# A gated scan with a binary feed-forward layer: half of a weight load on another queue, and a new order on every engine

**Profiler page.** The page is one execution under the profiler, slowest core; times in us unless marked ns, Lnnn a source line. Parts: engine busy times, 40 slices in busy tenths (PEclk is TensorE's granted clock), DMA queues, the critical chain, the costliest instruction groups (busy, mean ns, idle before and its releaser), DMA issues.

```text
span 70.5 us, 1322 instructions
## 1 busy us (share of the span) xinstructions
PE 63.5 (90%) x384; PEld 55.5 (79%) x384; DVE 56.4 (80%) x156; ACT 52.8 (75%) x111; POOL 21.3 (30%) x43
## 2 busy tenths in 40 slices
PE   4991799999999999999999999999999999999700
PEld 4990599988764788789879878988989998999600
DVE  0073993898999999999999999999999569327960
ACT  5123495999999999889999999889959432996400
POOL 5053146000000350380000708800166101935740
PEclk9999999999999999999999999999999999999999
DMA  0889996000000000000000000000000400002543
GB/s 0 216 225 304 335 335 182 7 0 0 0 9 0 5 5 0 0 0 0 0 0 0 0 0 9 0 0 0 0 0 0 149 0 9 0 0 73 155 122 102
DMA packets 7046, 3.95 MB, mean 56 GB/s; under 512 B 768, under 2 KB 6784, under 8 KB 7040
## 3 DMA queue, kind: packets, MB, share of 16 engines
q1 hardware_dynamic: 6752, 3.87, 18.5%
q10 hardware_dynamic: 288, 0.00, 0.2%
HBM read 2.82 MB, written 1.05 MB: 55 GB/s over the span
## 4 chain that ended last, share of the span: by engine, by line
PE 80%; DMA 5%; DVE 3%; SPq 2%; POOL 2%; issue 2%; ACT 1%; POOLq 1%; DVEq 0%
PE rows L662 18%; PE rows L629 10%; PE wide L647 5%; PE wide L645 5%; DMA win_sb<-in_W_inT 5%; PE wide L614 5%; PE wide L602 4%; PE wide L573 4%; PE wide L605 4%; PE wide L571 4%; PE wide L601 4%; PE wide L570 4%; PE wide L582 3%; PE turn L637 3%; PE wide L584 2%; PE wide L590 2%
## 5 line engine op out<-in xcount | busy, mean ns | idle before, releaser
L662 PE MATMUL rows<-bw2T,hid 128*128 128x128 f32 x128 | 15.2, 275 | 0.0
L662 PEld LDWEIGHTS rows<-bw2T,hid 128*128 128x128 f32 x128 | 14.9, 192 | 0.2
L381 ACT ACTIVATE hid<-wide,b_sb,alpha 128x512 f32<-128x512 f32 x16 | 11.4, 780 | 3.0 <-PE wide L647 3.0
L831 DVE TENSOR_TENSOR_SCAN s<-lam,s 128x512 f32<-128x512 f32 x8 | 9.5, 1210 | 0.0
L301 POOL TENSOR_TENSOR rstd<-mv,minus_half 128x2 f32<-128x2 f32 (+2 forms) x7 | 5.8, 827 | 12.3 <-DVE mv L902 12.3
L296 POOL TENSOR_TENSOR rstd<-mv,minus_half 128x4 f32<-128x4 f32 x4 | 4.7, 1186 | 14.3 <-DVE mv L855 14.3
L629 PEld LDWEIGHTS rows<-wout_sb,z 128*128 128x128 f32 x64 | 7.7, 191 | 0.9 <-issue 0.7
L629 PE MATMUL rows<-wout_sb,z 128*128 128x128 f32 x64 | 7.9, 276 | 0.0
L645 PE MATMUL wide<-x1T_hi,sign 128*128 128x512 f32 x16 | 6.7, 421 | 0.0
L291 POOL TENSOR_TENSOR rms_inv<-meansq,minus_half 128x4 f32<-128x4 f32 (+1 forms) x5 | 4.8, 964 | 5.4 <-DVE meansq L762 5.0
L647 PE MATMUL wide<-x1T_lo,sign 128*128 128x512 f32 x16 | 6.3, 396 | 0.0
(11 more groups left out here) (87 smaller groups left out, 145.5 us busy)
## 6 DMA issues: line engine op xcount, KB each, us to landing
x_sb<-in_x SPq DMA_DIRECT2D x3, 256.0 KB, 5.0
w_sb<-in_w SPq DMA_DIRECT2D x2, 256.0 KB, 5.6
out_y<-v SPq DMA_DIRECT2D x2, 256.0 KB, 2.3
out_y<-v SPq DMA_DIRECT2D x3, 128.0 KB, 1.8
x_sb<-in_x SPq DMA_DIRECT2D x2, 128.0 KB, 2.7
win_sb<-in_W_inT SPq DMA_DIRECT2D x2, 128.0 KB, 3.0
wdt_sb<-in_W_dtT SPq DMA_DIRECT2D x1, 256.0 KB, 4.8
w1T_sb<-in_w1T SPq DMA_DIRECT2D x1, 256.0 KB, 5.4
```

Of the source, the lines that this page charges most:

```text
L381: nc.scalar.activation(dst, wide[i % BANKS][:], func, **more).then_inc(chunk_taken, 1)
L662: last = nc.tensor.matmul(dst[:, j - a], hid[:, g % 2, c, j * P:(j + 1) * P], bw2T[:, c], start=(c == 0 and not residual), stop=(c == HC - 1))
L831: nc.vector.tensor_tensor_scan(s[:, g % 2, c], lam[:, g % 2, c], s[:, g % 2, c], 0.0, ALU.mult, ALU.subtract).then_inc(scan_done[g][c], 1)
```

**Timings so far.**

- median of 3: 71.9 us (71.17 to 72.52)
- profiled execution: 72.53 us, span 70.5 us
- TensorE busy from first to last slice: 63.5 us (90%)
- VectorE, ScalarE, GpSimd busy: 56.4, 52.8, 21.3 us
- filler matmuls (L675): 0.98 to 5.51 us
- group 0's row scales complete on GpSimd: 5.83 us
- TensorE busy, 12 to 60 us: 48.0 of 48 us
- VectorE busy, 20 to 50 us: 29.85 of 30 us
- shares of the chain that ended last: TensorE 80%, DMA 5%, VectorE 3%

**Computes.**

```python
# x: (8, 256, 128); inner width 256; hidden width 512
h  = x * rsqrt(mean(x * x, -1) + 1e-5) * w_norm
uv = einsum('bkd,ed->bke', h, W_in)          # W_in (512, 128): u rows, then z rows
u, z = silu(uv[..., :256]), uv[..., 256:]
lam = sigmoid(einsum('bki,ji->bkj', u, W_dt) + b_dt)
s_t = lam_t * s_{t-1} + (1 - lam_t) * u_t    # along the 256 steps of a sequence
y   = einsum('bki,di->bkd', s * silu(z), W_out)
x1  = layernorm(x + (x + y))
hid = gelu(einsum('bsd,hd->bsh', x1, mean(abs(w1), 1) * sign(w1)) + b1)
out = layernorm(x1 + einsum('bsh,dh->bsd', hid, mean(abs(w2), 1) * sign(w2)) + b2)
```

**Patch.** W_in's second half (the z weights) is issued by ScalarE's queue right behind the small w_norm load, and no longer as the fourth load of SyncE's. All four engines have a new order of calls. VectorE scales the rows of group 0 ahead of the low part of the z weights; VectorE takes the sums of squares of groups 2 and 3 and the scaling of group 2 from ScalarE, ScalarE keeps the scaling of group 3; group 0's gate is computed from the plain tiles, so the two copies and two subtractions that split its u are gone; one `lambdas` call goes from ScalarE to VectorE and one `layernorm1` call from VectorE to ScalarE. Later groups keep their work, in another order. The core of the diff:

```diff
-    squares_by_scalar = [2, 3]
-    squares_by_vector = [0, 1]
-    split_gate = {0, 2, 3}
+    squares_by_scalar = []
+    squares_by_vector = [0, 1, 2, 3]
+    split_gate = {2, 3}
     WARM = 10
 
-    offsets = [(1, 0, 0), (1, 2, 0), (1, 3, 0), (2, 1, 0), (2, 2, 0), (2, 2, 1)]
+    offsets = [(1, 0, 0), (1, 1, 0), (1, 2, 0), (1, 3, 0), (2, 1, 0), (2, 2, 0), (2, 2, 1)]
...
             sp.dma_start(x_sb[:, 0, 0:JH], x_dram[0][:, 0:JH]).then_inc(x_in[0], 16)
             sp.dma_start(win_sb[:, 0:INNER], W_inT[:, 0:INNER]).then_inc(win_in[0], 16)
             sp.dma_start(x_sb[:, 0, JH:J], x_dram[0][:, JH:J]).then_inc(x_rest_in, 16)
-            sp.dma_start(win_sb[:, INNER:2 * INNER], W_inT[:, INNER:2 * INNER]).then_inc(win_in[1], 16)
             load_x(1)
             sp.dma_start(wdt_sb[:], W_dtT.rearrange("(c p) n -> p c n", p=P)).then_inc(wdt_in, 16)
             load_x(2)
...
             act.dma_start(wnorm_sb[:], w_norm).then_inc(wnorm_in, 16)
+            act.dma_start(win_sb[:, INNER:2 * INNER], W_inT[:, INNER:2 * INNER]).then_inc(win_in[1], 16)
             act.dma_start(bdt_sb[:], b_dt).then_inc(bdt_in, 16)
             split_in(0)
+            halve_bdt()
             split_in(1)
-            halve_bdt()
             x_high_first(0)
             x_high_first(1)
             split_dt()
-            sums_of_squares(2)
             silu("u", 0, 0)
             silu("u", 0, 1)
+            silu("z", 0, 0)
             sign_w1()
-            silu("z", 0, 0)
-            scale_rows(2)
             sign_w2()
             x_high(1)
             silu("z", 0, 1)
-            x_high(2)
+            gate(0, 1)
+            scale_rows(3)
             gate(0, 0)
-            gate(0, 1)
-            lambdas(0, 0)
-            lambdas(0, 1)
             silu("u", 1, 0)
             silu("u", 1, 1)
+            lambdas(0, 0)
+            silu("z", 1, 0)
+            x_high(2)
+            gate(1, 1)
+            lambdas(1, 1)
+            gate(1, 0)
+            lambdas(1, 0)
...
             turn_x_first(1)
             project_first_high("u", 0, 0)
             project_first_high("u", 1, 0)
+            project_first_high("u", 0, 1)
             project_first_low("u", 0, 0)
-            project_first_high("u", 0, 1)
+            project_first_high("z", 0, 0)
+            project_first_high("u", 1, 1)
+            project_first_high("z", 0, 1)
+            project_first_low("u", 0, 1)
             project_first_low("u", 1, 0)
-            project_first_high("u", 1, 1)
-            project_first_low("u", 0, 1)
-            project_first_high("z", 0, 0)
+            project_first_high("z", 1, 0)
             project_first_low("u", 1, 1)
-            project_first_high("z", 0, 1)
             project_first_low("z", 0, 0)
-            project_first_high("z", 1, 0)
+            project_first_low("z", 1, 0)
+            project_first_high("z", 1, 1)
             project_first_low("z", 0, 1)
-            project_first_high("z", 1, 1)
-            project_first_low("z", 1, 0)
+            project_first_low("z", 1, 1)
+            project_gate(0, 1)
             turn_x(1)
-            project_first_low("z", 1, 1)
-            project_gate_by_parts(0, 0)
-            turn_x(2)
-            project_gate_by_parts(0, 1)
-            spread_scales()
+            project_gate(0, 0)
             project_in("u", 1, 0)
             project_in("u", 1, 1)
+            turn_x(2)
+            project_in("z", 1, 0)
+            project_gate(1, 1)
+            project_gate(1, 0)
             project_in("u", 2, 1)
             project_in("u", 2, 0)
-            project_gate(1, 0)
-            project_gate(1, 1)
             project_out(0)
...
             mean_squares(0, 0, 2)
             mean_squares(0, 2, 4)
             split_in_low(0)
-            split_in_low(1)
             scale_rows(0, 0, 2)
             scale_rows(0, 2, 4)
+            split_in_low(1)
+            x_low_first(0)
             mean_squares(1)
-            x_low_first(0)
             x_low_first(1)
             split_dt_low()
+            mean_squares(2)
+            mean_squares(3)
             scale_rows(1)
-            u_high(0, 0)
-            u_high(0, 1)
-            u_low(0, 0)
-            u_low(0, 1)
+            scale_rows(2)
             sums_of_w2()
+            x_low(1)
             scales_of_w1()
+            lambdas(0, 1)
+            drive(0, 1)
             diagonal_of_sums()
-            x_low(1)
+            scan(0, 1)
+            drive(0, 0)
+            scan(0, 0)
             x_low(2)
-            drive(0, 0)
-            drive(0, 1)
-            scan(0, 0)
-            scan(0, 1)
-            binarise_w2()
             gate_out(0)
...
```

More of the change, by code:

```diff
@@ L28, in gated_scan_then_binary_ffn @@
     assert D == P and GT % SEQ == 0 and TOK % GT == 0
-    steps = [("u", 0, 0), ("u", 0, 1), ("z", 0, 0), ("z", 0, 1), ("l", 0, 0), ("l", 0, 1), ("u", 1, 0), ("u", 1, 1),
[4 rows of a table removed]
+    steps = [("u", 0, 0), ("u", 0, 1), ("z", 0, 0), ("z", 0, 1), ("l", 0, 1), ("l", 0, 0), ("u", 1, 0), ("u", 1, 1),
[4 rows of a table added]
     nth = {step: i for i, step in enumerate(steps)}
@@ L44, in gated_scan_then_binary_ffn @@
     summed = [(3, 2)]
-    rows_order = [("a", 0, 0), ("s", 0, 0), ("s", 1, 0), ("s", 2, 0), ("y", 0, 0), ("s", 3, 0), ("y", 1, 0), ("y", 2,
+    rows_order = [("s", 0, 0), ("s", 1, 0), ("a", 0, 0), ("s", 2, 0), ("y", 0, 0), ("s", 3, 0), ("y", 1, 0), ("y", 2,
                   0), ("y", 2, 1), ("y", 3, 0), ("y", 3, 1), ("y", 3, 2)]
@@ L327, in _ @@
             inverse_deviation1(1)
+            offset1(1)
             inverse_deviation1(2)
@@ L480, in _ @@
             u_high(2, 0)
[L481 to L486, removed]
+            silu("z", 2, 1)
+            silu("z", 2, 0)
+            silu("z", 1, 1)
             gate(2, 1)
-            silu("z", 1, 1)
             x_high(3)
             lambdas(2, 1)
-            silu("z", 1, 0)
             gate(2, 0)
-            silu("z", 3, 0)
+            layernorm1(0, 0)
+            layernorm1(0, 1)
             lambdas(2, 0)
[L495 to L499, removed]
+            silu("u", 3, 1)
             x1_high(0)
-            silu("u", 3, 1)
             silu("u", 3, 0)
             u_high(3, 1)
+            silu("z", 3, 1)
+            silu("z", 3, 0)
             u_high(3, 0)
             nc.scalar.preload_act_table(ACT.Gelu)
+            gelu(0, 2)
+            gelu(0, 3)
             gelu(0, 0)
-            gelu(0, 3)
-            gelu(0, 2)
+            layernorm1(1, 0)
             gate(3, 0)
@@ L511, in _ @@
             lambdas(3, 0)
+            gate(3, 1)
             x1_high(1)
-            gate(3, 1)
             lambdas(3, 1)
@@ L516, in _ @@
             layernorm1(2, 1)
-            gelu(1, 1)
             x1_high(2)
             gelu(1, 2)
+            gelu(1, 1)
+            gelu(1, 3)
             gelu(1, 0)
-            gelu(1, 3)
+            gelu(2, 2)
+            gelu(2, 1)
+            gelu(2, 0)
             gelu(2, 3)
-            gelu(2, 0)
-            gelu(2, 1)
-            gelu(2, 2)
             layernorm1(3, 1)
             x1_high(3)
+            gelu(3, 0)
             gelu(3, 3)
+            gelu(3, 1)
             gelu(3, 2)
-            gelu(3, 1)
-            gelu(3, 0)
             layernorm2(1, 0)
@@ L699, in _ @@
-            project_gate_by_parts(0, 0)
-            turn_x(2)
-            project_gate_by_parts(0, 1)
-            spread_scales()
+            project_gate(0, 0)
             project_in("u", 1, 0)
             project_in("u", 1, 1)
+            turn_x(2)
+            project_in("z", 1, 0)
+            project_gate(1, 1)
+            project_gate(1, 0)
             project_in("u", 2, 1)
             project_in("u", 2, 0)
-            project_gate(1, 0)
-            project_gate(1, 1)
             project_out(0)
+            project_in("z", 2, 1)
@@ L710, in _ @@
+            project_in("z", 2, 0)
+            project_in("z", 1, 1)
             project_gate_by_parts(2, 1)
-            project_in("z", 1, 1)
             turn_x(3)
-            project_in("z", 1, 0)
             project_gate_by_parts(2, 0)
-            project_in("z", 3, 0)
[L716 to L722, removed]
+            project_out(1)
@@ L723, in _ @@
+            project_in("u", 3, 1)
+            turn_x1(0)
+            project_in("u", 3, 0)
+            project_in("z", 3, 1)
+            project_in("z", 3, 0)
+            spread_scales()
+            ffn_in(0, 2)
+            ffn_in(0, 3)
+            ffn_in(0, 0)
             project_out(2)
-            ffn_in(0, 0)
-            ffn_in(0, 3)
-            ffn_in(0, 2)
             project_gate_by_parts(3, 0)
@@ L731, in _ @@
             ffn_out(0, 0)
-            ffn_in(1, 1)
             turn_x1(2)
             ffn_in(1, 2)
+            ffn_in(1, 1)
+            ffn_in(1, 3)
             ffn_in(1, 0)
-            ffn_in(1, 3)
             project_out(3)
+            ffn_in(2, 2)
+            ffn_in(2, 1)
```

(47 more changed lines are left out.)

**After the run.** Run time went up by 0.86%.

The changed kernel takes 72.59 us (median of 20 runs, 71.91 to 73.25) beside 72.1 us (71.17 to 73.04) of the kernel before. The ratio is 1.0086, with a 95% interval of 1.0055 to 1.0118: about 0.6 us slower, where 70.2 us had been forecast. The profiled execution took 72.69 us, its span is 70.7 us (before: 72.53 and 70.5).

A forecast was written before the change was run, and what follows sets the result against it. TensorE was taken to bound the kernel, by its start, pace and work: 71.9 - 1.5 (start) - 0.7 (pace) + 0.5 (plain gate chunks) = 70.2 us, range 68.8 to 71.8.

The forecast's parts named there:

- The start: Group 0's rows scaled before the z weights' low part: first transposes at about 5.9 us, projections as much earlier, 1.5 us gained.
- The pace: 256-column matmuls go from 0.41 to 0.28 us sooner, as the pause before the transposes shrinks: 0 to 1.8 us, counted 0.7.
- The gate: Two of TensorE's gate chunks become plain, about 1.72 us each instead of 1.48 by parts: 0.5 us lost.
- the step that failed by being left out of the sum: VectorE gains 2.4 us of squares and scaling in its idle early stretch, loses 2.15 us of splitting; 20 to 50 us unchanged.
- a TensorE that never waits: TensorE bounds the kernel: never idle from its first transposes at 7.36 us until the tail, with 80% of the chain.
- The tail: The end of the kernel, where TensorE is no longer always busy, was to stay as it was.
- The way to the other side that was named: VectorE's squares wait for the last x load, delay group 1's scaling and starve TensorE: 73.5 us; slower was given 0.12.

**Why the prediction was wrong.**

The forecast was 70.2 us, in three terms: 1.5 us from the earlier start of TensorE, 0.7 us from its higher pace coming sooner, and 0.5 us back for two gate chunks that are no longer split. It came to 72.59 us beside 72.1 us before.

**The main cause of the outcome.** The early load gains, and the new division of work between ScalarE and VectorE, which the forecast had counted as free, costs more than that. The kernel before with the early load alone took 0.9907 of the time before (0.67 us less); with group 0's gate made plain as well 0.9951; with the division of work added to that 1.0130; and the change, which has the new order on top, 1.0086. So the early load brings 0.93%, the plain gate takes 0.44% (not resolved by itself), the division 1.8% (0.8% either way), and the new order gives back 0.44% (0.73% either way, so possibly nothing). That the division costs is shown; its size is less sure: by the medians of all executions it is 1.0%, and by TensorE's rows 1.00 us, 1.4%. In the changed kernel a loss of that size, 1.06 us, stands at a single wait of TensorE, told below. That the division is behind this wait too is inferred from adding it to the old order; the new order without the division was not tried.

**The start: right mechanism, mis-sized.** TensorE's wait for the scaled rows fell from 1.85 to 0.56 us, and its first projection began 1.28 us earlier, not 1.5. The early load alone, with 1.26 us, shortened the kernel by 0.67 us only. The first projection runs at the lower of TensorE's two clock levels, and an earlier start moves only work of that pace: its 256-column matmuls start 0.21 us apart there, and 0.12 us at the higher level. If the rise comes when it would have come anyway, half of the 1.26 us is gained. That is argued from these rows and agrees with the measured half. Two profiles bear it out: with the projection begun at 7.32 and 7.36 us, the higher level came at 10.2 us with the early load alone and at 12.4 us with the plain gate as well, and group 1's first projection began at 15.46 and 17.11 us. Of these 1.65 us the plain gate is some 0.5, and the rest is half of the 2.2 us between the rises. No run set the clock by itself.

**The pace: missed.** A shorter pause ahead of the transposes was to bring the higher level 0.7 us sooner. In the profile of the change the short starts began at 11.1 us, in that of the kernel before at 12.8; but with the same start of the projection, at 7.3 to 7.4 us, they began at 10.2 us in the kernel with the early load alone and at 12.4 us in that with the plain gate as well. It varies by more from run to run than the term was worth. With the start, the two terms gave 0.67 us of 2.2; how much of that is the pace, the times cannot tell. These 1.5 us are the other large piece of the miss of 2.4.

**The gate: about right.** Two plain gate chunks for two split ones were to cost 0.5 us. The added edit measured 0.3 us (0.44%, not resolved), in the expected direction. In the rows a plain chunk took 1.71 us, as forecast, beside 1.48 us for a split one.

**VectorE: the step that failed by being left out of the sum.** The forecast had VectorE's eight squares and a scaling fall in its idle early stretch, set them off against four splitting calls, and let its full stretch keep its work. No gain from the four splitting calls is seen: without them VectorE waits 2.5 us for a weight load. The squares and the scaling by themselves took 0.63% (0.59% either way; 0.1% by the medians of all executions, so it is not firm), and the decay call given to VectorE with the half normalisation given to ScalarE, for which the forecast had no term, another 1.16% (0.78%). With the division added to the old order, TensorE needed 28.33 instead of 27.33 us for the same matmuls between group 1's gates and group 2's second transposes, in pauses of under 0.4 us each: 0.27 us ahead of the first output product, which reads VectorE's gating, 0.36 ahead of the feed-forward rows, which wait for an activation on ScalarE, and 0.34 in between. Together the division is 1.3 us of the miss by the ratios, 1.0 by the rows.

**GpSimd, which was not looked at, and a TensorE that never waits.** The forecast took it that TensorE, once begun, goes without a pause to the tail, as before. The tail itself stayed (4.33 us behind TensorE's last matmul, before 4.31). But in the changed kernel TensorE, still 0.87 us ahead, reaches group 0's normalised rows at about 32.8 us, 1.7 us earlier than before, while the rows come only 0.2 us earlier; it waits 0.96 us, and its lead is gone. GpSimd's three small operations on 128x4 elements, which stand between VectorE's statistics and these rows, take 3.35 us there, where they took 2.4. The power (the variance to minus one half) takes 1.89 us where it begins beside VectorE's gating of two tiles in SBUF, and 1.01 where it begins beside a subtraction that reads the PSUM, the memory in which the matmuls' results land. The product (mean times inverse deviation) takes 1.17 us where it begins with a scan, 0.47 before. With a VectorE call that reads the PSUM put at that place (and two neighbours on TensorE and ScalarE moved for it), GpSimd took 1.01 and 0.48 us, TensorE's wait was gone, and the kernel took 1.0017 of the time before in place of 1.0086. That shows the cause of this wait. Its price is 0.69% (0.64% either way); by the rows some 0.35 us of the 0.96 reach TensorE's last matmul, as group 2's rows are then waited for. In the old order with the division GpSimd's three operations took no longer than before, so there the same 1.0 us is lost another way. The Trainium skill, page "SBUF — State Buffer", section "Who interferes with whom", says that a VectorE instruction with two inputs in SBUF contends with a GpSimd instruction that reads SBUF, while one with at most one such input, outside the two-port modes, does not; the traces agree, with 1.89 us where the power began beside the one and 1.01 us beside the other.

**The way to the other side that was named** was that the squares hold group 1's scaling, so that TensorE starves before group 1, at 73.5 us. It did not happen: the scaling ran at 11.03 us and TensorE took group 1's first transposes at 13.62 us without a wait. The kernel came out slower in another way.

**What fell on the way.** It was not TensorE's order alone: with the transposes two calls later the kernel took 1.0268, and the wait came up as 1.16 us behind them. Nor a single call of VectorE: with the statistics ahead of a scan the wait went, and 1.0133 stayed, as group 2's rows then came late. Nor, as far as it was tried, VectorE's early gap of 1.98 us: with work put there, 1.16 us of it were left and the wait stood at 0.99 us.

**What stays open.** How the division's 1.8% splits is only roughly known, and whether the squares and the scaling cost at all. The one profile of the kernel with these alone is of an execution of 73.51 us, over 1 us longer than all but one other: there GpSimd's three operations took 5.07 us and TensorE waited 1.71 us for group 0's rows. Whether the division, in the new order, makes the changed kernel's wait was not tried. Behind the first wait the rows of group 2 come with no slack: in three kernels in which TensorE took group 0's rows at 33.9, 32.8 and 32.8 us, it took group 2's at 47.2, 46.9 and 46.5. That this is what keeps a mended first wait from paying in full was seen in the rows, and not tried by itself.

**What to carry to other kernels.**

Where several engines are nearly full, moving a call from one to another can cost even if busy shares say that there is room: here it was paid in pauses of under 0.4 us of the engine that sets the end, so try the division apart from the gain it comes with (+1.8% hid a gain of 0.9%). An earlier start can be worth less than the time by which it is earlier, when what it moves runs at the slow pace (here 0.67 us for 1.26). And an engine that becomes faster runs into the next chain: before you count a lead, follow the rows that it will ask for next through every engine, GpSimd too.

**What the runs showed of the hardware that was not expected.**

TensorE's pace changes within the first 13 us, though the granted clock reads 1.0 there: the starts of 256-column matmuls go from 0.21 to 0.12 us apart, the levels of 1.2 and 2.4 GHz. Over the eleven profiles of these kernels the change came between 9.5 and 12.8 us, and not in step with TensorE's start: with the first projection at 7.2 to 7.5 us, in ten of them, it came anywhere from 9.5 to 12.4 us. Two kernels with the same instructions on TensorE up to there (10.2 and 12.4 us) differ by more than the effects under study, so a single profile cannot price such a change; this is argued to be a large part of the 1.3 to 1.9 us between the fastest and the slowest run. The Trainium skill, page "TensorE: Matmul & The Clock Gate", section "What's actually happening", gives 1.2 and 2.4 GHz as the clock's two states and calls the moment of the change one that varies from run to run; the traces agree, with the figures above.

GpSimd's operations on four elements per partition depend on what VectorE does beside them. The power took 1.01 us where it began beside a subtraction with one input in PSUM, 1.89 us where it began beside the gating of two tiles in SBUF. The product ended with VectorE's instruction of two SBUF inputs: at 32.09 us beside a scan that ended at 32.10, after 1.17 us, and with the PSUM call put first at 30.74 beside a product of two tiles that ended at 30.69, after 0.48. The change of sign between the two took 0.23 us in the changed kernel and 3.00 us in one execution in which VectorE ran its gating, two products and a scan, all of two SBUF inputs, without a break.
